# Graph attention on eight cores: the last chunk weighted into a score bank, and the slots laid anew

### What does this kernel compute?

```python
def ref(x, adj, Wq, Wk, Wv, Wo):          # x, adj: (16, 512, 512); W: (512, 512); 16 heads of 32
    h = relu(layernorm(x))
    q, k, v = split_heads(h @ Wq.T), split_heads(h @ Wk.T), split_heads(h @ Wv.T)
    a = einsum('bhnd,bhmd->bhnm', q, k) * 512 ** -0.5 + (adj + adj)[:, None]
    a = where(any(a != 0, axis=-1, keepdims=True), a, -inf)
    p = softmax(a, axis=-1)               # nan becomes 0
    o = einsum('bhnm,bhmd->bhnd', p, v)
    return x + merge_heads(o) @ Wo.T
```

### Which lines change?

Chunk 7 is weighted into the score bank that the third output tile used, once score unit 125 has been read from it; the third output tile takes `o_ps`, and waits only until chunk 6 has left it. In every chunk the query tiles 0, 1 and 2 are weighted together (384 columns) and tile 3 alone (128 columns); the copies of tile 2 go into `swapped` in its block order, and `pT` keeps tile 3 only. `r_row` is laid into `oT`. The number of units that VectorE turns is a table by chunk, with eight in each. The tables of slots, the choice of engine for copies, and the order of SyncE's loads are new.

```diff
-BLOCK_LAGS = (4, 3, 2, 3, 2, 2, 1, 1)
-COPIES_BY_VECTOR = ((2,), (1, 2, 4, 6), (1, 2, 4, 6), (0, 1, 2, 4), (1, 2, 4), (2, 4, 5), (0, 2))
-LAST_COPIES_BY_VECTOR = (2, 3, 5, 6, 7, 9, 10, 12, 15)
+TURNED_UNITS = (8, 8, 8, 8, 8, 8, 8, 8)
+BLOCK_LAGS = (4, 3, 2, 2, 2, 2, 1, 1, 1, 1)
+COPIES_BY_VECTOR = ((1, 2), (1, 2, 4), (1, 4, 6), (0, 1, 2, 3, 4), (1, 2, 4), (2, 5), (0, 2))
+LAST_COPIES_BY_VECTOR = (0, 2, 6, 9, 10, 13, 14)
...
-O_PLAN = {(0, 0): (80, (3, 0, 2, 3, 0, 1, 0, 2, 1), 89),
+O_PLAN = {(0, 0): (80, (3, 0, 5, 0, 0, 0, 0, 3, 1), 89),
...
-LAST_O_PLAN = {0: (116, 119, 124, 131),
-               1: (121, 121, 122, 131),
-               2: (125, 126, 126, 138),
-               3: (126, 135, 138, 141),
-               4: (126, 128, 142, 143)}
+LAST_O_PLAN = {0: (112, 120, 126, 131),
+               1: (118, 122, 126, 133),
+               2: (118, 124, 124, 138),
+               3: (128, 134, 140, 141),
+               4: (127, 127, 142, 145)}
...
-WEIGH_BLOCKS_AT, WEIGH_AT, WEIGH_LAST_AT = 14, 6, 6
+WEIGH_BLOCKS_AT, WEIGH_AT, WEIGH_LAST_AT = 10, 6, 6
...
-FINISH_AT = {'invert': 3, 'spread': 6, 'copy': 7, 'normalise': 8, 'round': 8}
+FINISH_AT = {'invert': 1, 'spread': 6, 'copy': 6, 'normalise': 8, 'round': 8}
...
-ROUND_WO_AT = (61, 66, 76, 86)
+ROUND_WO_AT = (62, 69, 76, 84)
...
-        turned = sb("turned", [P, QUADS * HALF * N // QUADS])
-        swapped = sb("swapped", [P, QUADS * HALF * N // QUADS])
-        pT = sb("pT", [P, 2, PER, N])
+        turned = sb("turned", [P, MOST * N])
+        swapped = sb("swapped", [P, ROOM * N])
+        pT = sb("pT", [P, PER, N])
...
-        r_row = sb("r_row", [P, CU, HD])
+        r_row = oT[:, :].rearrange("p (u d) -> p u d", d=HD)
...
-        weighs = [(n, nt, nt + 2) for n in range(B * CHUNKS) for nt in range(0, NT, 2)][:-1] + singles
+        weighs = [(n, *tiles) for n in range(last) for tiles in ((0, NT - 1), (NT - 1, NT))] + [(last, 0, 2)] + singles
...
         def pT_of(g):
-            return pT[:, g % CU // PER % 2, g % PER, :]
+            nt, j = divmod(g % CU, PER)
+            return pT[:, j, :].rearrange("p (m q b) -> p m q b", m=NT, q=QUADS) if nt == NT - 1 else swapped_by_head[:, j, :, nt]
...
         def o_bank(s, i):
             _, first, end = out_tile(s, i)
-            bank = s_ps[:, late_unit(i) % (AHEAD + 1), :] if s == B - 1 and i >= 2 else proj_bank("o", s, i)
+            if s == B - 1 and i >= 2:
+                bank = o_ps[:, :] if i == 2 else s_ps[:, late_unit(i) % (AHEAD + 1), :]
+            else:
+                bank = proj_bank("o", s, i)
             return bank[:, first:end]
+        def pv_bank(n):
+            return s_ps[:, late_unit(2) % (AHEAD + 1), :] if n == last else o_ps[:, :]
...
             load_v(0)
             load_v(1)
+            load_qk("q", wq, 0)
+            load_qk("q", wq, 1)
+            load_adj(0, 1)
             load_qk("k", wk, 0)
-            load_qk("q", wq, 0)
-            load_qk("k", wk, 1)
-            load_adj(0, 1)
-            load_qk("q", wq, 1)
             load_adj(0, 0)
             fill_stack(0, 0)
+            load_qk("k", wk, 1)
...
                 if steps[0] == 0:
-                    if s == 1 and tile >= 2:
+                    if s == 1 and tile == 2:
+                        pe.wait_ge(oT_done, last)
+                    elif s == 1 and tile > 2:
                         pe.wait_ge(neg_a, late_unit(tile) + 1)
...
-                if first == 0 and n:
+                if first == 0 and n == last:
+                    pe.wait_ge(neg_a, late_unit(2) + 1)
+                elif first == 0 and n:
                     pe.wait_ge(oT_done, n)
...
-                        moving = swapped_by_head[:, j, m] if blocks else pT[:, at, j, m * P:(m + 1) * P]
+                        moving = swapped_by_head[:, j, m, first:end] if end < NT else pT[:, j, m * P:(m + 1) * P]
```

More of the change, by code:

```diff
@@ L34 @@
 FIRST_SLOT = -AHEAD - 1
-BLOCK_LAGS = (4, 3, 2, 3, 2, 2, 1, 1)
-COPIES_BY_VECTOR = ((2,), (1, 2, 4, 6), (1, 2, 4, 6), (0, 1, 2, 4), (1, 2, 4), (2, 4, 5), (0, 2))
-LAST_COPIES_BY_VECTOR = (2, 3, 5, 6, 7, 9, 10, 12, 15)
-QK_PLAN = {(0, 1): ((-2, (11, 0, 1), 1, 1), (0, (1, 2, 9), 3, 3)),
[6 rows of a table removed]
-V_PLAN = {(0, 1): (-3, (8,), 0),
[L51 to L56, removed]
@@ L58 @@
-O_PLAN = {(0, 0): (80, (3, 0, 2, 3, 0, 1, 0, 2, 1), 89),
[3 rows of a table removed]
-LAST_O_PLAN = {0: (116, 119, 124, 131),
-               1: (121, 121, 122, 131),
-               2: (125, 126, 126, 138),
-               3: (126, 135, 138, 141),
-               4: (126, 128, 142, 143)}
-NORM_PLAN = ((4, 13), (4, 15), (7, 15), (11, 16))
-HT_PLAN = ((16, 16, 18), (18, 18, 20), (18, 21, 22), (22, 22, 23))
-WEIGH_BLOCKS_AT, WEIGH_AT, WEIGH_LAST_AT = 14, 6, 6
+TURNED_UNITS = (8, 8, 8, 8, 8, 8, 8, 8)
+BLOCK_LAGS = (4, 3, 2, 2, 2, 2, 1, 1, 1, 1)
@@ new lines @@
+COPIES_BY_VECTOR = ((1, 2), (1, 2, 4), (1, 4, 6), (0, 1, 2, 3, 4), (1, 2, 4), (2, 5), (0, 2))
+LAST_COPIES_BY_VECTOR = (0, 2, 6, 9, 10, 13, 14)
+QK_PLAN = {(0, 1): ((-2, (6, 2, 4), 1, 1), (1, (4, 8), 3, 3)),
[6 rows of a table added]
+V_PLAN = {(0, 1): (-3, (8,), 0),
[6 rows of a table added]
+O_PLAN = {(0, 0): (80, (3, 0, 5, 0, 0, 0, 0, 3, 1), 89),
[3 rows of a table added]
+LAST_O_PLAN = {0: (112, 120, 126, 131),
[3 more added lines that the diff above has]
+               4: (127, 127, 142, 145)}
@@ L74 @@
+NORM_PLAN = ((8, 10), (9, 17), (12, 18), (16, 22))
+HT_PLAN = ((16, 16, 18), (18, 18, 21), (18, 19, 22), (22, 22, 23))
+WEIGH_BLOCKS_AT, WEIGH_AT, WEIGH_LAST_AT = 10, 6, 6
 WEIGH_LAST_BLOCKS_AT = 9
-FINISH_AT = {'invert': 3, 'spread': 6, 'copy': 7, 'normalise': 8, 'round': 8}
-FINISH_LAST_AT = {'invert': 3, 'spread': 6, 'copy': 6, 'normalise': 7, 'round': 7, 'split': 10}
-FINISH_LAST_BLOCKS_AT = {'invert': 1, 'spread': 6, 'copy': 7, 'normalise': 9, 'round': 10, 'split': 11}
-ROUND_WO_AT = (61, 66, 76, 86)
+FINISH_AT = {'invert': 1, 'spread': 6, 'copy': 6, 'normalise': 8, 'round': 8}
@@ L82 @@
+FINISH_LAST_AT = {'invert': 5, 'spread': 6, 'copy': 6, 'normalise': 7, 'round': 7, 'split': 10}
+FINISH_LAST_BLOCKS_AT = {'invert': 1, 'spread': 6, 'copy': 7, 'normalise': 10, 'round': 10, 'split': 11}
+ROUND_WO_AT = (62, 69, 76, 84)
 KEEP_AT = 8
@@ L115, in graph_attention @@
     HALF = 2 * PER
+    MOST = 10
+    ROOM = 3 * PER
     WO_STAGES = 2
@@ L147, in graph_attention @@
         ring = sb("ring", [P, RING, N])
-        turned = sb("turned", [P, QUADS * HALF * N // QUADS])
-        swapped = sb("swapped", [P, QUADS * HALF * N // QUADS])
-        pT = sb("pT", [P, 2, PER, N])
+        turned = sb("turned", [P, MOST * N])
+        swapped = sb("swapped", [P, ROOM * N])
+        pT = sb("pT", [P, PER, N])
         oT = sb("oT", [P, N])
         by_quad = [t.rearrange("p (q w) -> p q w", q=QUADS) for t in (turned[:, :], swapped[:, :])]
-        turned_by_unit = turned[:, :].rearrange("p (q u m b) -> p u m q b", q=QUADS, u=HALF, m=NT)
-        swapped_by_head = swapped[:, :].rearrange("p (q t j m b) -> p j m t q b", q=QUADS, t=2, j=PER, m=NT)
+        turned_by_unit = turned[:, :].rearrange("p (q u m b) -> p u m q b", q=QUADS, u=MOST, m=NT)
+        swapped_by_head = swapped[:, :].rearrange("p (q t j m b) -> p j m t q b", q=QUADS, t=ROOM // PER, j=PER, m=NT)
         oT_hi = (sb("oT_hi", [P, CHUNKS, N], F32R), w_hi["q"][:, :, :, :].rearrange("p c k m -> p c (k m)"))
@@ L292, in by_blocks, with width @@
         def by_blocks(g):
-            return g % CU < HALF
+            return g % CU < TURNED_UNITS[g // CU]
         def block_turns(g):
             return sum(by_blocks(i) for i in range(g + 1))
+        def width(n):
+            return TURNED_UNITS[n] * P
         def pe_turns(g):
@@ L323, in pT_of, with by_column @@
         def pT_of(g):
-            return pT[:, g % CU // PER % 2, g % PER, :]
+            nt, j = divmod(g % CU, PER)
+            return pT[:, j, :].rearrange("p (m q b) -> p m q b", m=NT, q=QUADS) if nt == NT - 1 else swapped_by_head[:, j, :, nt]
+        def by_column(bank):
+            return bank.rearrange("p (m q b) -> p m q b", m=NT, q=QUADS)
         def pT_free(engine, g):
             if g >= CU:
-                engine.wait_ge(pv, weighed(g // CU - 1, NT))
+                engine.wait_ge(pv, weighed(g // CU - 1, NT if g % CU // PER == NT - 1 else NT - 1))
         bank_order = []
@@ L426, in exchange @@
             def exchange(n):
-                sp.wait_ge(blocks_T, (n + 1) * HALF)
+                sp.wait_ge(blocks_T, block_turns((n + 1) * CU - 1))
                 if n == 0:
@@ L434, in exchange @@
                 else:
-                    sp.wait_ge(pv, weighed(n - 1, 2))
+                    sp.wait_ge(pv, weighed(n - 1, NT - 1))
                 for r in range(QUADS):
@@ L439, in exchange @@
                         if i != r:
-                            sp.dma_start(by_quad[1][r * BLOCK:(r + 1) * BLOCK, i], by_quad[0][i * BLOCK:(i + 1) * BLOCK, r]).then_inc(
-                                exchanged[r], 16)
```

(63 more changed lines are left out.)

### What did one profiled run look like?

How to read it: one execution, slowest core, us unless ns; L and a number is a source line. 1 busy time by engine, 2 the same in 40 slices (tenths; PEclk the granted TensorE clock), 3 DMA queues, 4 the chain that set the end, 5 groups by cost and what they waited for, 6 DMA issues and landing times.

```text
span 213.9 us, 4666 instructions; the slowest of 8 cores (209.3 to 213.9 us)
## 1 busy us (share of the span) xinstructions
PE 198.5 (93%) x1472; PEld 154.5 (72%) x1472; DVE 169.3 (79%) x422; ACT 150.3 (70%) x360; POOL 106.3 (50%) x141
## 2 busy tenths in 40 slices
PE   7999589999899999999999999998899977979894
PEld 7997368888667887688678867884778545658674
DVE  2846116997999899989995897969989999897163
ACT  2254255759698888798878896997698599768330
POOL 2440233948712961396119967951696085038400
PEclk9999999999999999999999999999999999999999
DMA  7898996079883588358879986999588788638304
GB/s 152 150 301 251 222 223 226 3 180 212 202 210 89 124 205 187 76 131 196 218 197 234 207 200 202 198 190 231 136 202 236 168 193 192 193 104 203 76 21 178
DMA packets 18792, 38.06 MB, mean 178 GB/s; under 512 B 3792, under 2 KB 4048, under 8 KB 18768
## 3 DMA queue, kind: packets, MB, share of 16 engines
q1 hardware_dynamic: 18768, 37.76, 73.5%
HBM read 10.49 MB, written 2.10 MB: 59 GB/s over the span
## 4 chain that ended last, share of the span: by engine, by line
PE 59%; DVE 11%; DMA 10%; SPq 10%; issue 5%; ACT 3%; POOL 1%; DVEq 0%; ACTq 0%
PE proj_ps L537 14%; PE s_ps L636 9%; SPq L440 9%; PE o_ps L682 8%; PE t_ps L644 8%; PE proj_ps L587 6%; DMA swapped<-turned 6%; PE proj_ps L611 4%; DVE turned L808 4%; DVE ring L796 4%; DMA qk_stack<-qk_parts 3%; PE s_ps L553 3%; PE o_ps L691 2%; DMA rows<-in_x 1%; PE s_ps L611 1%
## 5 line engine op out<-in xcount | busy, mean ns | idle before, releaser
L958 ACT ACTIVATE ring<-ring,neg_max 128x512 f32<-128x512 f32 x128 | 91.9, 720 | 28.4 <-DVE neg_max L796 27.9
L796 DVE CUSTOM_DVE_ANT_0 ring<-s_ps,adj_sb 128x512 f32<-128x512 f32 x128 | 83.3, 676 | 13.8 <-PE s_ps L636 13.4
L636 PE MATMUL s_ps<-qk_stack 96*128 96x512 f32 x128 | 54.3, 443 | 4.8 <-DMA qk_stack<-qk_parts 2.4
L808 DVE STREAM_TRANSPOSE turned<-ring 128x512 f32<-128x512 f32 x64 | 41.6, 688 | 2.7 <-ACT ring L958 1.7
L644 PE MATMUL t_ps<-ident,ring 128*128 128x128 f32 x256 | 38.6, 274 | 2.9 <-ACT pT L964 2.5
L644 PEld LDWEIGHTS t_ps<-ident,ring 128*128 128x128 f32 x256 | 30.7, 140 | 12.3 <-ACT ring L958 3.8
L1102 POOL COPY swapped<-turned 32x1024 f32<-32x1024 f32 x32 | 33.1, 1035 | 4.8 <-DVE turned L808 1.9
L636 PEld LDWEIGHTS s_ps<-qk_stack 96*128 96x128 f32 x128 | 23.7, 189 | 12.2 <-DVE neg_max L796 5.0
L813 DVE COPY pT<-t_ps 128x512 f32<-128x512 f32 x25 | 17.3, 690 | 10.2 <-PE t_ps L644 9.8
L958 ACT ACTIVATION_READ_ACCUMULATOR ring<-ring,neg_max 128x1 f32 x128 | 24.5, 191 | 0.0
L964 ACT ACTIVATE pT<-t_ps 128x512 f32<-128x512 f32 x39 | 22.8, 586 | 1.4 <-PE t_ps L644 1.4
(11 more groups left out here) (111 smaller groups left out, 362.6 us busy)
## 6 DMA issues: line engine op xcount, KB each, us to landing
qk_stack<-qk_parts SPq DMA_DIRECT2D x96, 128.0 KB, 2.9
swapped<-turned SPq DMA_DIRECT2D x96, 128.0 KB, 2.3
rows<-in_x SPq DMA_DIRECT2D x8, 256.0 KB, 4.9
adj_sb<-in_adj SPq DMA_DIRECT2D x8, 256.0 KB, 4.8
v_first<-in_x SPq DMA_DIRECT2D x8, 256.0 KB, 3.7
out<-v_first SPq DMA_DIRECT2D x7, 256.0 KB, 2.6
turned<-in_wv SPq DMA_DIRECT2D x2, 512.0 KB, 10.7
wo_stage<-in_wo SPq DMA_DIRECT2D x4, 256.0 KB, 5.4
```

The source lines that it names most:

```text
L636: nc.tensor.matmul(s_ps[:, g % (AHEAD + 1), :], stack[:, 0, j, nt * P:(nt + 1) * P], stack[:, 1, j, :], start=True, stop=True).then_inc(sc ...
L796: nc.vector.tensor_tensor_reduce(ring[:, g % RING, :], s_ps[:, g % (AHEAD + 1), :], adj_sb[:, nt, :], -2.0, 3e38, ALU.add, ALU.min, neg_ma ...
L808: nc.vector.transpose(turned_by_unit[:, u], ring[:, g % RING, :]).then_inc(blocks_T, 1)
L958: nc.scalar.activation(ring[:, g % RING, :], ring[:, g % RING, :], ACT.Exp, bias=neg_max[:, g % UNITS:g % UNITS + 1], scale=-1.0, accum_ou ...
```

### How fast was the old version?

| what | value |
|---|---|
| median of 3 runs | 217.33 us (216.58 to 219.61) |
| profiled execution: its own time, and its span | 215.65 us, 213.9 us |
| spans of the cores | 209.3 to 213.9 us |
| TensorE busy | 198.5 us (93%), 1472 matmuls |
| VectorE busy | 169.3 us (79%) |
| ScalarE busy | 150.3 us (70%) |
| GpSimd busy | 106.3 us (50%) |
| median issue to landing of a `qk_stack` transfer | 2.9 us (x96) |
| median issue to landing of a `swapped` transfer | 2.3 us (x96) |

### What did the forecast say?

TensorE, busy for 93% of the span, was taken as the bound, so gains come only from its idle time: 217.3 - 2.4 - 1.0 - 0.3 + 1.0 = 214.6 us. The prediction was 214.8 us, range 212.4 to 217.6 us.

### Faster or slower?

Run time went down by 1.4%.

| what | before | after |
|---|---|---|
| median of 12 runs, us | 217.3 | 213.57 |
| lowest run, us | 215.04 | 212.31 |
| profiled execution: its span, us | 213.9 | 211.7 |
| spans of the eight cores, us | 209.3 to 213.9 | 208.3 to 211.7 |
| median of the eight spans, us | 212.4 | 210.6 |

The ratio is 0.9863, with a 95% interval of 0.9826 to 0.9899: about 3.0 us less. A ratio of an experiment is to the kernel before, run on the same chip.

The account below looks back on a forecast made before the run.

Parts of the forecast that it names:

- The step on the first stack: At the start, moving wk's second part behind the Q and K transfers returns TensorE's whole 2.4 us wait.
- The danger the prediction named: wk's second part, issued after twelve transfers, reaches ScalarE too late, ahead of the first units' exponentials: near 222 us.
- The step on wo's split: Output product's 1.3 us wait for wo's split: last slice rounded two slots earlier, product later, gains 1.0 us.
- The step on the third output tile: Begun at slot 118, not 125, it may fill the 1.3 us before a late score matmul; 0.3 us counted.
- The cost of 384 and 128 columns: Weighting in 384 and 128 columns, not twice 256, costs at most 0.3 us per chunk, near 1 us over seven.

### Why was the prediction right in the time and only partly in its reasons?

The kernel took 0.9863 of the time before (0.9826 to 0.9899), 213.57 us, where 214.8 us in a range of 212.4 to 217.6 was forecast.

- **The main cause** is the slots and the order of loads, not the banks and the layout that name the change. With the new layout and banks alone the kernel took 1.0029 of the time before; with the new tables and loads alone, in the old layout, 0.9889. The largest part that an experiment singles out is the place of two loads of wo, 256 KB each, which stood in the queue right ahead of the exchange of the turned blocks of chunk 4. Put back there in the changed kernel, with two neighbours, they raise the ratio from 0.9863 to 0.9954, the two intervals just touching at 0.9899; that is 2.0 us of the 3.0 by the ratios (the second against only two executions of the kernel before) and 1.0 us by the median times (214.54 against 213.57). Moved alone in the kernel before, they lower the mean span of a core from 212.2 to 210.4 us, where the changed kernel has 210.2; the time of the slowest core, 0.9953 of that before, has too wide an interval to say more.

  The loads act in two ways. The exchange behind them landed late, with a median of 5.3 us from issue to landing on core 0 against 2.3 with the loads moved, and VectorE, which may not turn the next chunk before that, stood 0.5 to 1.7 us on seven of eight cores; after the change it does so on two, and on all eight with the loads put back, and TensorE's time from one weighting to the next grew by just that wait. And the third slice of wo was issued last of four loads and was wanted by ScalarE at slot 76; ScalarE stood up to 2.2 us on three of eight cores before, hardly after (0.4 us on one), and on all eight when it was put back.

  The prediction had neither term. The wait for the slice doesn't occur on the slowest core, the one it was made from; the late exchange does, as a transfer of 6.26 us in that core's chain of waits, but only the end of that chain, TensorE's 1.3 us for the split of wo, was counted. The Trainium skill, Perfetto Trace Analysis, under Tensor Engine Instruction, calls ScalarE, VectorE and GpSimd strict FIFO; the trace agrees, with exponentials behind the late rounding and TensorE standing 1.62 us for a copy.
- **The step on the first stack** ("I expect the whole 2.4 us back, and TensorE, full for the next 100 us, carries it on") failed as put. The wait went, on every core, but it had stood at 2.4 us on one core of eight and at 0.9 on another, and with these loads alone the kernel took 1.0041 of the time before: the load moved back now delayed the second sample's rows, for which VectorE stood up to 3.30 us at slot 4. With the statistics moved to slot 8 as well it took 0.9968 (0.9920 to 1.0015), about 0.7 us at best estimate, and nothing by the far end of its interval. With the old opening put back in the changed kernel no loss shows (mean span of a core 209.8 us, over four executions, against 210.2). The danger the prediction named was on the right load but on the wrong engine: ScalarE's wait for wk was at most 2.2 us after, on a core that at 209.7 us was among the fastest. The Trainium skill, DMA: Bandwidth & Descriptors, under Queues, rings and completion order, says that each DMA engine consumes the descriptors of a ring in order; the trace agrees, as the second sample's rows, then behind those 512 KB, landed later: on core 3 the median from issue to landing of their four loads went from 5.3 to 8.4 us.
- **The step on wo's split** (1.0 us, from rounding two slots earlier and using it later) had the wrong lever. Those slots, added to the ones above, took the wait away and left the ratio at 1.0024, since the second slice's later split held SyncE for 2.3 us and delayed the third slice's load and the exchange. The order of the loads alone left the same wait on one core of eight (0.5 us), where six had it, with the rounding where it was: the wait was the end of the chain that began with the late exchange.
- **The step on the third output tile** (0.3 us) is not settled: with its old slots the changed kernel took 0.9904 (0.9874 to 0.9935), but its mean time, 213.5 us, and the mean span of a core, 210.0 us against 210.2, show no loss. That the exchange of turned blocks still sets the end holds for the slowest core after, where the last weighting waits for it by 1.0 us, and for four others (0.4 to 1.5 us), not for the remaining three.
- **The cost of 384 and 128 columns** (1.0 us) was mis-sized: it is zero, 3.59 us per chunk either way from start to start. It did not follow from its own two figures either. A line through 34 ns for 128 columns and 59 ns for 256 gives 84 ns for 384, and 84 + 34 is twice 59. The 0.3 us per chunk is 32 times the 9 ns by which two matmuls of 128 columns exceed one of 256, but the change leaves the number of matmuls at 64 per chunk.

So the sum came out near by luck: a term that was missing (1 to 2 us) took the place of terms that were too large. What is left open: how the late exchange and the late third slice share what the wo loads cost the slowest core, what the two neighbours moved with them did, and how the rest of the gain divides over the other slots.

### What carries over to other kernels?

Where the slowest of eight cores sets the time, read the waits of all cores: a load that lands just in time waits on another core in each run, and need not show on the slowest one. Follow a wait back through its chain before choosing the lever: TensorE's wait for the split began with a transfer that landed 5 us earlier, and late. Order a queue of loads by when the data is wanted, and when one load moves, move the first user of what now stands behind it too; an engine in order turns one late load into a stop for everything behind it. For the length of a stretch take the difference of starts, not the sum of busy times.

### What was not expected of the hardware?

The same load order lands very differently on the eight cores: before, the first stacked pieces let TensorE stand 2.38 us on core 7, 0.93 us on core 4, 0.2 and 0.3 us on two others and not at all on four, with the same program and nearly the same start of the projections (12.01 to 12.68 us). And 32 + 32 matmuls of 384 and 128 columns take as long as 64 of 256, 3.59 us, in four column groups of 32.
